# Attention's first three quads loaded during the projection, and row units of the second quad moved into the rounds

## What was changed

A new class holds the q, k and v buffers of attention from before the projection on, and loads them. SyncE issues the loads of quads 0, 1 and 2 after the projection's units 4, 6 and 8, GpSimd writes the rows of ones. Ahead of round 0 stand now 48 + 20 row units; a round does up to 56, never past quad q+2, until the earlier schedule is caught up. The order of the units within a quad and the unit at which the shift is turned change with it.

```diff
+class Heads:
...
+    def load(self, sp, g, b):
+        tokens = slice(b * self.S, (b + 1) * self.S)
+        for rows, parts, base in ((self.q_rows[g], Q_PART, 0), (self.k_rows[g], K_PART, HEADS * HD)):
+            for i, part in enumerate(parts):
+                src = self.parts[part, base + g * QUAD * HD:base + (g + 1) * QUAD * HD, tokens]
+                sp.dma_start(rows[i * HD:(i + 1) * HD, :, :], src.rearrange("(h r) n -> r h n", r=HD)).then_inc(self.loaded[g], 16)
+        sp.dma_start(self.v_ones[g][:, :, :], self.v[b, :, :, g * self.VW:(g + 1) * self.VW]).then_inc(self.v_loaded[g], 16)
+
+    def ones(self, pool, g):
+        pool.memset(self.k_rows[g][SCORE_ROWS:P, :, :].rearrange("p h n -> p (h n)").bitcast(F32), self.TWO_ONES).then_inc(self.ones_ready, 1)
...
+                EARLY = (4, 6, 8)
...
+                    if u in EARLY:
+                        if u == EARLY[0]:
+                            for i in range(2):
+                                sp.wait_ge(parts_stored[i], ONE + 16 * QKT)
+                                sp.wait_ge(v_stored[i], ONE + 16)
+                        heads.load(sp, EARLY.index(u), 0)
...
+                pool.wait_ge(rstd_ready, ONE + 2)
+                for g in range(NQUAD):
+                    heads.ones(pool, g)
+                    pool.wait_ge(heads.ones_ready, ONE + g + 1)
...
-        for qt in reversed(range(QT)):
+        for qt in (QT - 2, QT - 1, *reversed(range(QT - 2))):
...
-        TURN_AT = 12
+        TURN_AT = 4
...
+        START, CATCH_UP = 20, 56
...
+            done, out = NU + START, []
+            for q in range(B * NQUAD):
+                until = min(done + CATCH_UP, NU * (q + 3), NU * B * NQUAD)
+                first, last = ends[done - 1], ends[until - 1]
+                out.append([done + sum(1 for n in range(done, until) if middle(n) - first <= (last - first) * m / at) for m in marks])
+                out[-1][-1] = until
+                done = until
...
-                for g in range(3):
-                    load(g, g, 0, used=False)
                 load_shift(0, 0)
...
-                act.wait_ge(ones_ready, ONE + 3)
-                for g in range(1, NQUAD):
-                    act.activation(ones_rows(g), ones_rows(0), ACT.Copy).then_inc(ones_copied, 1)
...
-                dve.memset(ones_rows(0), TWO_ONES).then_inc(ones_ready, 1)
-                dve.wait_ge(ones_ready, ONE + 3)
+                dve.wait_ge(mask_ready, ONE + 2)
...
-                pe.wait_ge(ones_ready, ONE + 3)
-                for g in range(2):
-                    pe.wait_ge(loaded[g], ONE + 16 * 12)
-                    rows_until(g, g, 0, NU)
+                rows_until(0, NU + START)
                 pe.wait_ge(shift_loaded[0], ONE + 16)
-                pe.wait_ge(ones_copied, ONE + NQUAD - 1)
...
+                heads = Heads(h, parts, v_ones)
+                h.start_sems()
```

More of the change, by code:

```diff
@@ L10 @@
 from contextlib import ExitStack
+from itertools import accumulate
 import concourse.bass as bass
@@ L164, in is_unit, with __init__, project_qkv @@
     return not isinstance(u, int) or 0 <= u < units
-def project_qkv(nc, x, w_packed, b_packed, ident, parts_out, v_out):
+class Heads:
+    TWO_ONES = 1 + 0x3F80 / 2 ** 23
+    def __init__(self, place, parts, v):
+        B, _, KT, VCOLS = v.shape
+        self.parts, self.v, self.S, self.VW = parts, v, KT * P, VCOLS // NQUAD
+        self.q_rows = [place.sb(f"q{g}", [P, QUAD, self.S], BF16) for g in range(NQUAD)]
+        self.k_rows = [place.sb(f"k{g}", [P, QUAD, self.S], BF16) for g in range(NQUAD)]
+        self.v_ones = [place.sb(f"v{g}", [P, KT, self.VW]) for g in range(NQUAD)]
+        self.loaded, self.v_loaded = place.sems("loaded", NQUAD), place.sems("v_loaded", NQUAD)
+        self.ones_ready = place.sem("ones_ready")
+    def load(self, sp, g, b):
[7 more added lines that the diff above has]
+        pool.memset(self.k_rows[g][SCORE_ROWS:P, :, :].rearrange("p h n -> p (h n)").bitcast(F32), self.TWO_ONES).then_inc(self.ones_ready, 1)
+def project_qkv(nc, x, w_packed, b_packed, ident, parts_out, v_out, heads):
     B, S, E = x.shape
@@ L392, in _, with attend @@
                 rounds(pe, body, UNITS, NBUF)
-def attend(nc, parts_in, v_in, identb, mask, out_T, inverse_out):
-    B, _, KT, _ = v_in.shape
+def attend(nc, heads, identb, mask, out_T, inverse_out):
+    B, _, KT, _ = heads.v.shape
     S = KT * P
     HPAD = 2 * HD
-    VW = QUAD * HPAD
+    q_rows, k_rows, v_ones, loaded, v_loaded = heads.q_rows, heads.k_rows, heads.v_ones, heads.loaded, heads.v_loaded
     with Place(nc, "att") as place:
         sb, ps, sem, sems = place.sb, place.ps, place.sem, place.sems
-        q_rows = [sb(f"q{g}", [P, QUAD, S], BF16) for g in range(NQUAD)]
-        k_rows = [sb(f"k{g}", [P, QUAD, S], BF16) for g in range(NQUAD)]
-        v_ones = [sb(f"v{g}", [P, KT, VW]) for g in range(NQUAD)]
         wide_mask = sb("wide_mask", [P, S], BF16)
@@ L423, in attend @@
         o_ps = ps("o_ps", [P, HALF])
-        loaded = sems("loaded", NQUAD)
-        v_loaded = sems("v_loaded", NQUAD)
         shift_loaded = sems("shift_loaded", NQUAD)
-        ones_ready, ones_copied, gate_open = sem("ones_ready"), sem("ones_copied"), sem("gate_open")
+        mask_ready, gate_open = sem("mask_ready"), sem("gate_open")
         row_ready, row_used = sems("row_ready", NROW), sems("row_used", NROW)
@@ L483, in paced_rows @@
             columns = [width + 32 for _, _, _, width in units]
-            out = [sum(1 for n in range(NU) if sum(columns[:n]) + columns[n] / 2 <= sum(columns) * m / at) for m in marks]
-            out[-1] = NU
+            ends = list(accumulate(columns * B * NQUAD))
+            middle = lambda n: ends[n] - columns[n % NU] / 2
+            done, out = NU + START, []
[5 more added lines that the diff above has]
+                done = until
+            assert done == NU * B * NQUAD
             return out
@@ L510, in quad_loop @@
                     body(b, g, b < B - 1 or g < NQUAD - 2, b < B - 1 or g < NQUAD - 3)
-        TWO_ONES = 1 + 0x3F80 / 2 ** 23
-        def ones_rows(g):
-            return k_rows[g][SCORE_ROWS:P, :, :].rearrange("p h n -> p (h n)").bitcast(F32)
         place.start_sems()
@@ L522, in _, with load @@
             def _(sp):
[L523 to L535, removed]
+                def load(q, g, b):
+                    sp.wait_ge(probs_used[NPROB - 1], ONE + BLKS * (q - 3))
+                    heads.load(sp, g, b)
                 def load_shift(q, g):
@@ L577, in _ @@
             def _(pool):
-                pool.memset(wide_mask[:, 0:S - P], 0.0).then_inc(ones_ready, 1)
-                pool.tensor_copy(wide_mask[:, S - P:S], mask[:, :]).then_inc(ones_ready, 1)
+                pool.memset(wide_mask[:, 0:S - P], 0.0).then_inc(mask_ready, 1)
+                pool.tensor_copy(wide_mask[:, S - P:S], mask[:, :]).then_inc(mask_ready, 1)
                 pool.memset(gate[:, :], 0.0).then_inc(gate_open, 1)
@@ L725, in turn, with rows_until @@
                     return pe.transpose(row_ps[0][TURNED].bitcast(BF16), shift[:, :, :].rearrange("p a b -> p (a b)"), identb[:, :])
-                def rows_until(q, g, done, until):
+                def rows_until(done, until):
                     for n in range(done, until):
-                        row_unit(q, g, n)
+                        q, u = n // NU, n % NU
+                        if u == 0:
+                            pe.wait_ge(loaded[q % NQUAD], ONE + 16 * 12 * (q // NQUAD + 1))
+                        row_unit(q, q % NQUAD, u)
                 def scores(q, g, k, h):
@@ L762, in body @@
                     q = b * NQUAD + g
[L763 to L766, removed]
+                    done = PACE[q - 1][-1] if q else NU + START
                     for n, ((ahead, k), kv) in enumerate(ORDER):
@@ L777, in body @@
                                 scores(q + 1, (g + 1) % NQUAD, k, h)
-                            if two:
-                                rows_until(q + 2, g2, done, PACE[n * QUAD + h])
-                                done = PACE[n * QUAD + h]
+                            rows_until(done, PACE[q][n * QUAD + h])
+                            done = PACE[q][n * QUAD + h]
                         pv(q, g, b, kv)
-                    assert not two or done == NU
                 PACE = paced_rows()
-                pe.wait_ge(ones_ready, ONE + 3)
-                for g in range(2):
-                    pe.wait_ge(loaded[g], ONE + 16 * 12)
-                    rows_until(g, g, 0, NU)
+                rows_until(0, NU + START)
                 pe.wait_ge(shift_loaded[0], ONE + 16)
-                pe.wait_ge(ones_copied, ONE + NQUAD - 1)
                 for k in range(PV_LAG):
@@ L1628, in block_kernel @@
             load_constants(nc, place, ident, identb, mask)
-            project_qkv(nc, x, w_packed, b_packed, ident, parts, v_ones)
-            attend(nc, parts, v_ones, identb, mask, att_T, inverse)
```

(5 more changed lines are left out.)

## What the kernel has to compute

```python
qkv = layernorm(x) @ W_packed + b_packed
q, k, v = split(qkv, 3); qh, kh, vh = heads(q), heads(k), heads(v)
scores = einsum('bhqd,bhkd->bhqk', qh, kh) / sqrt(16)
scores = where(causal, scores, -inf)
attn = einsum('bhqk,bhkd->bhqd', softmax(scores), vh)
```

## Baseline

| what | value |
|---|---|
| time, median of 3 runs | 2935.86 us (2934.59 to 2937.24) |
| profiled execution: time, span | 2931.5 us, 2929.8 us |
| PE, DVE, ACT, POOL busy over the span | 93%, 78%, 50%, 26% |
| mean granted TensorE clock | 0.964 of full |
| DMA over the span | 385.94 MB, 132 GB/s |

### Profiler output for the unedited kernel

One profiled execution on the slowest core, in us unless ns is written; L12 is line 12 of the kernel. 1 busy time (PEld: TensorE's weight loads), 2 busy tenths in 40 slices (PEclk: granted clock), 3 DMA queues, 4 the chain that ended last, 5 costly groups with the idle time before them and its releaser, 6 DMA issues. The chain is left out here.

```text
span 2929.8 us, 51256 instructions
## 1 busy us (share of the span) xinstructions
PE 2716.0 (93%) x19008; PEld 1948.8 (67%) x19008; DVE 2286.1 (78%) x4927; ACT 1461.2 (50%) x2532; POOL 749.0 (26%) x850
## 2 busy tenths in 40 slices
PE   7978999999999998476999999999999986999998
PEld 4642333333333332255999999999999975999997
DVE  7978888988989884286888888888888854666664
ACT  4541777777777777254222223222222313666664
POOL 4540221212222121263223222322322220111111
PEclk9985999999999999798999999999999997999999
DMA  6876464655546460573434544444454435666663
GB/s 208 271 242 97 74 111 84 102 92 94 99 86 108 87 102 25 165 242 115 88 98 107 130 107 107 103 101 99 107 132 105 108 85 204 209 224 209 226 208 111
DMA packets 349745, 385.94 MB, mean 132 GB/s; under 512 B 18868, under 2 KB 299832, under 8 KB 339000
## 3 DMA queue, kind: packets, MB, share of 16 engines
q1 hardware_dynamic: 349496, 382.67, 50.8%
HBM read 221.91 MB, written 159.91 MB: 130 GB/s over the span
## 5 line engine op out<-in xcount | busy, mean ns | idle before, releaser
L608 ACT ACTIVATE att_probs<-att_col_ps 128x512 f32<-128x512 f32 (+3 forms) x1536 | 662.0, 496 | 264.7 <-PE att_col_ps L738 246.3
L1249 PE MATMUL disp_ring<-moe_phi,moe_xfT 128*128 128x128 f32 x4096 | 482.7, 277 | 9.7 <-ACT disp_kept L1216 7.1
L1237 POOL TENSOR_TENSOR disp_probs<-disp_probs,disp_inverse 128x1024 f32<-128x1024 f32 x128 | 301.4, 2355 | 736.7 <-DVE disp_inverse L1173 736.7
L1221 ACT ACTIVATE disp_probs<-disp_probs 128x1024 f32<-128x1024 f32 x128 | 135.3, 1057 | 699.9 <-DVE disp_probs L1157 699.9
L1262 PE MATMUL disp_slots_ps<-disp_probs,moe_xf 128*128 128x128 f32 x4096 | 478.3, 275 | 2.7 <-POOL disp_probs L1237 2.7
L1249 PEld LDWEIGHTS disp_ring<-moe_phi,moe_xfT 128*128 128x128 f32 x4096 | 471.7, 193 | 10.7 <-ACT disp_kept L1216 7.7
L1262 PEld LDWEIGHTS disp_slots_ps<-disp_probs,moe_xf 128*128 128x128 f32 x4096 | 469.9, 192 | 4.6 <-POOL disp_probs L1237 3.1
L717 PE MATMUL att_row_ps<-att_k,att_q 96*128 96x512 bf16 (+3 forms) x1536 | 428.6, 339 | 41.7 <-DMA att_k<-parts 25.0
L738 PE MATMUL att_col_ps<-att_q,att_k 99*128 99x512 bf16 (+3 forms) x1536 | 438.4, 332 | 18.3 <-ACT att_probs L608 17.7
L738 PEld LDWEIGHTS att_col_ps<-att_q,att_k 99*128 99x128 bf16 x1536 | 147.2, 97 | 383.1 <-issue 180.4
L1596 PE MATMUL comb_o_ps<-comb_y_both,comb_hi 128*128 128x512 f32 x1024 | 374.3, 404 | 11.2 <-DVE comb_lo L1527 11.2
(11 more groups left out here) (116 smaller groups left out, 3422.5 us busy)
## 6 DMA issues: line engine op xcount, KB each, us to landing
logits<-disp_kept SPq DMA_DIRECT2D x128, 512.0 KB, 5.3
comb_rows<-logits SPq DMA_DIRECT2D x64, 1024.0 KB, 5.4
parts<-qkv_parts SPq DMA_DIRECT2D x64, 384.0 KB, 2.8
att_q<-parts SPq DMA_DIRECT2D x192, 128.0 KB, 5.1
att_k<-parts SPq DMA_DIRECT2D x192, 128.0 KB, 7.6
v_ones<-qkv_v_ones SPq DMA_DIRECT2D x16, 1024.0 KB, 5.7
att_v<-v_ones SPq DMA_DIRECT2D x32, 512.0 KB, 10.1
att_T<-att_o_sb SPq DMA_DIRECT2D x32, 512.0 KB, 3.1
```

Source lines behind the costliest of these rows:

```text
L608: ins = act.activation(probs[i][:, h, 0:width], col_ps[slot][:, 0:width], ACT.Exp, scale=float(HD) ** -0.5)
L1237: pool.tensor_tensor(probs[t % NPROB][:, :, :], probs[t % NPROB][:, :, :], inverse[t % 2][:, :].unsqueeze(1).to_broadcast([P, B, P]), ALU. ...
L1249: ins = pe.matmul(ring[slot][:, b, :], xfT[:, e, b * S + t * P:b * S + (t + 1) * P], phi_sb[:, e, bass.ds(c * P, P)], start=(e == 0), stop ...
```

## Forecast, written ahead of the run

The prediction took nothing to be hidden between projection and attention, and the projection's VectorE and DMA to be nearly full. Gain 28 less 10, 1 and 14 leaves 3 us, rounded up to 5: 2931 us, range 2912 to 2948.

## Measured

New time over old: 1.007, so slower.

The changed kernel takes 2956.14 us (median of 6 runs, 2950.26 to 2958.93) against 2935.61 us before (6 runs): 1.007 of it, 95% interval 1.0057 to 1.0083. It is 20.5 us slower; faster by 5 us was forecast, with a range that ended at 2948 us. The profiled execution took 2957.88 us, its span is 2956.2 us.

What follows compares the result with a forecast made beforehand.

Steps and rivals of the forecast that it cites:

- the wait for the first loads goes: At the stage change to attention: with loads already done, the first row unit starts at about 209.7 us, saving 13.6 us.
- 28 row units fewer ahead of round 0: Before round 0: row units go at VectorE's pace, 50 in 25 us, so putting off 28 saves 14 to 15 us.
- the same units in rounds 0 to 3: In attention's first rounds, TensorE nearly full: 28 put-off units cost 9.5 us at 0.34 each; 10 taken as VectorE nearly fills.
- another block of semaphores, set up before the projection: The additional block of semaphores was estimated to cost about 1 us.
- stops of VectorE at the x tile: In the projection: x tiles issued behind three 2 MB loads may land late and stop VectorE at the statistics; 14 us.
- overlapped with the idle fifth of the DMA, I take 5: In the projection: each load's worst cost of some 10 us is cut to 5 by idle DMA time; 14 for three.
- full price: In the projection: at worst each early quad load costs some 10 us, before any overlap with idle DMA time.
- TensorE's lead: In the projection: its first stop may hide there, so the 3 us saved was rounded up to 5.
- The prediction's way to a slower time: In the projection: every load stops VectorE 10 us and TensorE's clock falls, adding 30 us or more; about 2950 us.

## Review

### Why the prediction was wrong

The forecast was 2931 us, 5 us faster; the kernel became 20.5 us slower. The main cause of that: each of the three quad loads put into the projection stops VectorE for 9.1 us, 27.3 us in all, for an x tile (the input of a later unit) that SyncE issues behind the load, and the wait that the early loads take away at the stage change gives back only 13.7 us. With the loads put back at attention's start, and nothing else changed, the time falls from 2956.1 to 2939.0 us.

Point by point, as the prediction put it and as it was measured between the marks of the two traces:

| step | predicted, us | measured, us |
|---|---|---|
| the wait for the first loads goes | -13.6 | -13.7 |
| 28 row units fewer ahead of round 0 | -14 to -15 | -12.9 |
| the same units in rounds 0 to 3 | +10 | +10.3 |
| another block of semaphores, set up before the projection | +1 | +0.8 |
| stops of VectorE at the x tile | +14 | +27.3 |
| rows of ones by GpSimd in the projection | not priced | +4.9 |
| order of the units, rounds 4 to 28 | not priced | +2.9 |
| last three rounds, rest | - | +1.4 |
| sum | -3 | +21.0 |

- **The step that failed: "overlapped with the idle fifth of the DMA, I take 5".** The prediction named the right stop (the x tile behind the load must land within about one unit) and its full price, 10 us each, and then halved it because the DMA engines were idle for a fifth of the projection, so that the three stops stood in the sum at 14 us. They measured 27.3, near the full price. (Three times 5 is 15; the sum has 14.) The 2 us by which the sum was rounded up, as the first stop might hide in TensorE's lead, did not come either: the first stop is 8.92 us, and from unit 4 to unit 6 the v stores fall 8.6 us further behind. An idle share helps over many units; a tile that VectorE wants about 11 us after its turn in the queue is not helped by idle time that comes later. The DMA view of the first load, 86 to 113 us, shows it (tenths busy and GB/s in 40 slices of 0.68 us):

```profile
DMA  9999789996999999999999999999999999999999
GB/s 347 473 437 388 231 307 191 155 106 155 182 127 124 143 146 118 137 146 118 137 146 111 125 200 291 299 340 344 379 366 366 388 381 461 382 364 388 367 378 387
```

  For some 11 us the engines are nearly full and move only 106 to 182 GB/s, while the load is in flight. Then x tiles and stores follow, the later slices at 340 to 461 GB/s. No slice of these 27 us falls below six tenths, so hardly any idle time is left into which the load could have gone.
- **The full price was near by luck in part.** It counted the load's bytes on the DMA engines. Behind the first load the x tile was issued 7.8 us later than in the kernel before and took 5.0 us longer to land, with some 4 us to spare: the larger part of the delay is that SyncE issues 13 DMAs first. In attention, where the DMA engines were 0.05 busy over the 25 us before, SyncE takes 6.15 us for 13 such DMAs:

```profile
272.42 2.74 SPq L188 DMA_DIRECT2D heads_q<-parts  x6
275.20 2.77 SPq L188 DMA_DIRECT2D heads_k<-parts  x6
278.01 0.56 SPq L189 DMA_DIRECT2D heads_v<-v_ones  x1
```

- **What was order and what was bytes.** With the x tile issued ahead of the load the waits for x fall to 13.7 us and the time to 2941.7 us: half of the stop was the tile's place. The rest is waits for the tile issued one unit later. With the tile ahead and four units between the loads instead of two each still cost 4.7 to 5.8 us. With the tile behind the load and four units between, two stops of 8.05 and 10.01 us stayed, and the third load, with no x tile left to issue behind it, still stopped VectorE for 4.1 us, as ScalarE waited for a store of the parts. So each load costs its time alone: it holds up the queue for longer than what is behind it can wait. How much of that is SyncE's time to issue and how much the DMA engines' time was not separated: neither issuing the loads from another engine nor smaller pieces, spread over more units, were tried.
- **Queue order.** The Trainium skill, "DMA: Bandwidth & Descriptors", Queues, rings and completion order, says that each DMA engine takes the descriptors of one issuing engine's ring in the order of the ring. The traces agree: the x tile took 11.6 us to land behind the load, 7.9 us issued just ahead of it, and 6.6 us in the kernel before.
- **Why the load moves so few GB/s stays open.** Each of its twelve DMAs for q and k writes 16 partitions. The Trainium skill, "SBUF — State Buffer", Door 1: The DMA port swizzle, says that the DMA rate hangs on how many ports the partitions of a transfer reach, and gives 104 GB/s for partitions 0 to 15. The trace of the kernel before has 144 GB/s where only such loads run, several in flight, against 276 GB/s in the projection; no run here writes the same bytes over more partitions, so the cause is not shown.
- **Missed: the rows of ones.** The prediction did not look at the operations that moved to GpSimd. Beside them VectorE's normalise of unit 1 took 7.65 us instead of 1.38, and the first v store came 5.7 us late, the block of semaphores included. With the ones written in attention again it came 4.8 us earlier and the time was 2949.9 us.
- **Missed: the steady rounds.** They take 28.62 us instead of 28.50; with the old order of the units and the old place of the shift's turn 28.50 again. What in the order costs TensorE the 0.12 us is open.
- **Right: the front and the rounds.** The gain at the stage change is 13.7 + 12.9 = 26.6 us, and the units that were put off cost 10.3 in rounds 0 to 3. Taken alone, then, the row units gain 2.6 us, and the new order that came with them costs 2.9 us in rounds 4 to 28: together they gain nothing.
- **The clock cost nothing that shows.** The prediction's way to a slower time had TensorE's clock fall in the stops. The granted clock did fall, to 0.80 to 0.93 in the stretches of 25 us from 100 to 200 us, after TensorE had waited for VectorE. The projection is 33.3 us longer, of which 5.7 are at the start and 27.3 are VectorE's waits; 0.3 us are left.

### What to carry to other kernels

Before a load is moved into a stage that is "only" 80% busy on its DMA engines, compare how much later the next transfer behind it in the queue will land with how long that one can wait: here, at the first load, 12.8 us later against some 4 us to spare for an x tile, and the gain of 13.7 us was paid back twice. Count the time to issue the load's DMAs as well as its bytes. Issue first what is needed soonest; the x tile ahead of the load gave 14 us back, though not all. And price each operation that changes engines, even one off the critical path, by what runs beside it there.

### What the runs showed of the hardware

Beside GpSimd's memsets of 32 x 2048 f32 (1.83 us each) VectorE's normalise of 128 x 256 f32 went at the memsets' pace: four normalises took 7.65 us beside four memsets and 1.38 us without them. The Trainium skill, "SBUF — State Buffer", Who interferes with whom, says that VectorE's tensor_scalar can run in a mode that needs a port pair shared with GpSimd, and that the loser of the pair is blocked for the whole instruction. The trace agrees: each of the four took 1.97 us, about one memset.

Full DMA engines are not one rate: within the same 27 us, with nine tenths or more busy in nearly every slice, they moved 106 to 182 GB/s while the quad load was in flight and 340 to 461 GB/s later, when stores and x tiles followed.
